# Feed-forward rows: scaling moved from ScalarE and GpSimd to VectorE

**Trace summary.** The page is one execution under the profiler, slowest core; times in us unless marked ns, Lnnn a source line. Parts: engine busy times, 40 slices in busy tenths (PEclk is TensorE's granted clock), DMA queues, the critical chain, the costliest instruction groups (busy, mean ns, idle before and its releaser), DMA issues.

```text
span 813.4 us, 12386 instructions
## 1 busy us (share of the span) xinstructions
PE 731.3 (90%) x3928; PEld 596.2 (73%) x3928; DVE 692.5 (85%) x1857; ACT 340.1 (42%) x593; POOL 217.5 (27%) x194
## 2 busy tenths in 40 slices
PE   7999997979979797997979899797988979799973
PEld 6878886868768686886868678686867868687751
DVE  4899979798897979979797997979799797978897
ACT  4423442534434353443535444253444425344351
POOL 0011024060421506033050603305060230605115
PEclk9999999999999999999999999999999999999997
DMA  7210101111020110202011020111102011100102
GB/s 261 104 53 1 53 1 52 52 52 52 0 103 0 52 52 25 78 0 78 25 52 52 0 103 0 55 48 52 52 0 103 0 52 52 52 0 1 53 0 104
DMA packets 20081, 39.08 MB, mean 48 GB/s; under 512 B 992, under 2 KB 1120, under 8 KB 20064
## 3 DMA queue, kind: packets, MB, share of 16 engines
q1 hardware_dynamic: 20064, 38.87, 13.6%
HBM read 22.09 MB, written 16.78 MB: 48 GB/s over the span
## 4 chain that ended last, share of the span: by engine, by line
PE 54%; DVE 36%; issue 7%; ACT 1%; DVEq 1%; DMA 1%; SPq 0%; POOL 0%
PE ring L306 35%; PE gram L402 11%; DVE ae L824 7%; DVE st L691 4%; DVE hT_lo L679 3%; DVE y_lo L679 3%; DVE ae L840 2%; DVE ae L801 2%; DVE deg L831 2%; PE ring L437 2%; PE ring L333 2%; DVE coef L838 2%; DVE ae L818 1%; PE ring L354 1%; DVE kmat L842 1%
## 5 line engine op out<-in xcount | busy, mean ns | idle before, releaser
L529 ACT ACTIVATE y_hi<-ring 128x512 fp32r<-128x512 f32 x130 | 77.8, 600 | 162.3 <-PE ring L306 159.4
L306 PE MATMUL ring<-wvo_hi,hT_lo 128*128 128x512 f32 x256 | 101.9, 398 | 0.0
L306 PE MATMUL ring<-wvo_hi,hT_hi 128*128 128x512 f32 x256 | 100.9, 394 | 0.9 <-DVE y_lo L679 0.9
L306 PE MATMUL ring<-wvo_lo,hT_hi 128*128 128x512 f32 x256 | 101.1, 395 | 0.0
L1022 POOL TENSOR_TENSOR rstd<-ve,minus_half 128x4 f32<-128x4 f32 x16 | 16.2, 1012 | 313.3 <-DVE ve L697 313.3
L679 DVE TENSOR_TENSOR y_lo<-ring,y_hi 128x512 fp32r<-128x512 f32 x130 | 84.5, 682 | 7.9 <-ACT y_hi L529 7.7
L1041 POOL TENSOR_TENSOR rstd<-ve,minus_half 128x2 f32<-128x2 f32 x32 | 22.4, 701 | 222.2 <-DVE ve L697 222.2
L1032 POOL TENSOR_TENSOR y<-y,x 128x512 f32<-128x512 f32 x60 | 80.0, 1333 | 4.7
L1030 POOL TENSOR_TENSOR y<-y,rhs_scale 128x512 f32<-128x512 f32 x60 | 79.4, 1323 | 0.0
L402 PE MATMUL gram<-y_lo,hT_hi 128*128 128x256 f32 x256 | 72.3, 283 | 0.0
L402 PE MATMUL gram<-y_hi,hT_hi 128*128 128x256 f32 x256 | 72.3, 283 | 0.0
(11 more groups left out here) (150 smaller groups left out, 1779.4 us busy)
## 6 DMA issues: line engine op xcount, KB each, us to landing
xr<-in_x_dram SPq DMA_DIRECT2D x16, 1024.0 KB, 5.3
out_dram<-y SPq DMA_DIRECT2D x15, 1024.0 KB, 4.3
xr<-in_L_gnn_W_lang_dram SPq DMA_DIRECT2D x4, 256.0 KB, 5.6
y<-in_L_gnn_W_O_dram SPq DMA_DIRECT2D x1, 1024.0 KB, 8.1
xr<-in_L_gnn_W_grav_dram SPq DMA_DIRECT2D x1, 1024.0 KB, 10.3
x<-in_L_gnn_W_V_dram SPq DMA_DIRECT2D x1, 1024.0 KB, 13.7
y<-in_L_ffn_rhs_dram SPq DMA_DIRECT2D x1, 1024.0 KB, 8.3
out_dram<-xr SPq DMA_DIRECT2D x4, 256.0 KB, 2.1
```

The source lines that it names most:

```text
L306: mm = nc.tensor.matmul(dst, lhs(a, k), rhs(b, k), start=(n == 0), stop=(n == last))
L529: return nc.scalar.activation(dst, src, ACT.Copy)
```

**Starting point.**

- median of three runs: 816.77 us (814.37 to 817.42)
- the profiled execution: span 813.4 us; of its own time only the span is on record
- busy, share of the span: PE 90%, DVE 85%, ACT 42%, POOL 27%
- chain that ended last: PE 54%, DVE 36%, issue 7%, ACT 1%, POOL 0%
- mean granted TensorE clock: 0.964

**Reference program.**

```python
def _L0_ffn_ref(lhs, rhs):
    lhs_scale = _absmax_scale(lhs, (2,))      # one per row
    rhs_scale = _absmax_scale(rhs, (0,))      # one per column
    q_lhs = jnp.clip(jnp.round(lhs / lhs_scale), -INT8_MAX, INT8_MAX).astype(jnp.int8)
    q_rhs = jnp.clip(jnp.round(rhs / rhs_scale), -INT8_MAX, INT8_MAX).astype(jnp.int8)
    acc = jax.lax.dot_general(q_lhs, q_rhs, (((2,), (0,)), ((), ())), preferred_element_type=jnp.int32)
    return acc.astype(jnp.float32) * lhs_scale * rhs_scale

x = x + _L0_gnn_ref(_layernorm(x), adj, W_lang, W_grav, W_V, W_O, gate_logit, log_sigma)
x = x + _L0_ffn_ref(_layernorm(x), ffn_rhs)
```

**Modification.** The four feed-forward row blocks of a step are read from PSUM by VectorE, with one scalar_tensor_tensor that multiplies by the row scale and by rhs_scale. They stand at the end of VectorE's program for a step, behind the last hT_lo. ScalarE's ffn_rows and GpSimd's multiplication go. In the last step VectorE's rows stand between x1_rows and scales. The four row blocks of the very last tile were already made in this way (L1002).

```diff
-            def ffn_rows(t, half):                                  # ScalarE
-                for g in (2 * half, 2 * half + 1):
-                    act.wait_ge(ffn_done, G * t + g + 1)
-                    nc.scalar.activation(y[:, g, :], bank("ffn", g)[:], ACT.Copy, scale=q_scale_of(t)[:, g:g + 1]).then_inc(ffn_out, 1)
...
-                if prev:
-                    ffn_rows(t, 0)
-                    ffn_rows(t, 1)
...
             for half in range(2):
                 center(LAST, half)
-                ffn_rows(LAST - 1, half)
...
+            def ffn_rows(t, g):                                     # VectorE
+
+                dve.wait_ge(ffn_done, G * t + g + 1)
+                nc.vector.scalar_tensor_tensor(y[:, g, :], bank("ffn", g)[:], q_scale_of(t)[:, g:g + 1], rhs_scale[:],
+                                               ALU.mult, ALU.mult).then_inc(ffn_out, 1)
...
                 hT_lo_chunk(i + 1, C - 1)
+                if prev:
+                    for g in range(G):
+                        ffn_rows(t, g)
...
             for half in range(2):
                 x1_rows(last, half)
+            for g in range(G):
+                ffn_rows(t, g)
             for half in range(2):
                 scales(last, half)
...
                 for g in range(G):                                  # GpSimd, y_rows
                     pool.wait_ge(ffn_out, G * t + g + 1)
-                    nc.gpsimd.tensor_tensor(y[:, g, :], y[:, g, :], rhs_scale[:], ALU.mult).then_inc(ffn_scaled, 1)
-                    pool.wait_ge(ffn_scaled, G * t + g + 1)
                     nc.gpsimd.tensor_tensor(y[:, g, :], y[:, g, :], x1[:, g, :], ALU.add).then_inc(y_ready, 1)
```

More of the change, by code:

```diff
@@ L188, in adj_gnn_ffn_kernel @@
         qscale_ready, qinv_ready, qmul_ready, qround_ready, q_ready = (sem(n) for n in ("qscale_ready", "qinv_ready", "qmul_ready", "qround_ready", "q_ready"))
-        ffn_out, ffn_scaled, y_ready, last_y_ready, stored = (sem(n) for n in ("ffn_out", "ffn_scaled", "y_ready", "last_y_ready", "stored"))
+        ffn_out, y_ready, last_y_ready, stored = (sem(n) for n in ("ffn_out", "y_ready", "last_y_ready", "stored"))
         def rows(ap):
```

**Forecast.** The loop was taken as bound by a TensorE stretch followed by a VectorE stretch ending in kmat. Rows +2.8 and passes -3.5 gave -0.7 us for 14 iterations, about -10, plus about -3 at the end: 803 us, range 791 to 818.

**Effect.** New time over old: 0.9597, so faster.

With the change the kernel takes 782.84 us, median of four runs (782.3 to 784.05), against 817.1 us for the kernel before in the same comparison (814.37 to 818.25): ratio 0.9597, 95% interval 0.9574 to 0.962, so 4% faster. The forecast was 803 us with a range of 791 to 818: the direction was right, the gain two and a half times as large as forecast.

What follows compares the result with a forecast made beforehand.

Steps and rivals of the forecast that it cites:

- Where it acts: Loop period: a TensorE stretch, then a VectorE stretch from last hT_lo to kmat; taking rows off ScalarE alone brings nothing.
- The cost of the rows: VectorE stretch, right after the last hT_lo: four rows at about 0.70 us add 2.8 us an iteration.
- The passes: VectorE stretch beside GpSimd, four passes fewer: L824 about -2 us, deg -0.9, coef about -0.6, together -3.5 an iteration.
- The sum of the prediction: Each of 14 iterations: +2.8 - 3.5 = -0.7 us, about -10 us.
- The end of the kernel: Last stage: 5.3 us of passes taken away against 2.8 us of rows added, about -3 us.
- The slower rival: VectorE stretch: four remaining passes still hold most L824s; +1.3 us an iteration, about 835 us; slower by over 0.5%: 0.14.

**Why the prediction had the direction right and the size wrong.**

The main cause of the measured outcome: GpSimd's eight elementwise passes a step held up VectorE operations that stand on the way to kmat, the mixed edge matrix for which TensorE waits, and four of the eight are gone. The operations held are the gravity edges (four 128x128 products per step of the exponentials and the edge mask) and two small products of the mix, deg and coef. With GpSimd's multiplications left out and nothing else changed, the kernel took 744.55 us, 71 less than before. With the rows moved to VectorE and the multiplications kept, it took 850.1 us, 34.5 more. The sum of the two, -36.6 us, is close to the change's -34.3 us. In a step of the changed kernel it is -3.95 us for the operations that GpSimd held, +2.63 for the rows and -0.73 for TensorE's clock, where the step as a whole is 2.06 us shorter.

- *Where it acts.* The prediction said that a step is a TensorE stretch and then a VectorE stretch that ends in kmat, and that relieving ScalarE brings nothing by itself. Both held: the waits for kmat went from 58.3 us to 4.0, and the kernel with the rows moved and the multiplications kept was slower.
- *The cost of the rows.* Forecast +2.8 us a step. In the trace the next operations begin 2.63 us later, and the runs give 2.51 to 2.76 us. Right.
- *The passes, the term that was too small.* Forecast was -3.5 us a step: -2 for the gravity edges, -0.9 for deg, -0.6 for coef. The mechanism was right, the first gravity edge still held (1.27 us) and the other three free (0.28 us). But the stretch from the first gravity edge to kmat went from 8.00 to 4.05 us: 2.30 for the gravity edges, 0.95 for deg and 0.70 for coef, 3.95 in all, so the sum lacked 0.45 us here. Most of the 0.45 us lies with the edges. The prediction went by the mean of all 64, 998 ns, but the first four and the last four meet no pass and take 0.28 to 0.29 us; the 48 of the twelve steps took 1103 ns on average.
- *The step that failed: TensorE's clock, for which the sum had no term.* The sum of the prediction gave -0.7 us a step, and -2.06 was measured. Of the 1.36 us between them 0.73 are the clock's, which the prediction left out without a word, 0.45 the passes' and 0.17 the rows'. Before, each wait of about 4.3 us for kmat was followed by about 3 us at a granted clock of 0.50 (1.2 GHz). When matmuls that do nothing useful kept TensorE busy in that wait, in the kernel before, the clock stayed at 1.00 and a step took 0.81 us less; the whole kernel took 807.86 us instead of 815.63. The stretch in which TensorE works, from kmat to VectorE's last hT_lo, fell from 28.65 to 27.77 us there, to 27.77 as well with the multiplications left out, and to 27.92 in the changed kernel (27.75 to 27.78 in its steps that follow a step at full clock). So the clock's part is shown on the kernel before; no run held the changed kernel's clock down, and for that kernel it rests on this agreement of lengths. The Trainium skill, page "TensorE: Matmul & The Clock Gate", section "What's actually happening", tells of an idle TensorE whose clock is throttled to 1.2 GHz and released by activity; the trace before agrees (0.50 after 4.27 us of waiting, 1.00 again 3 us later).
- *The worth of the passes and the clock together.* With either kernel the four passes are worth more than the 3.95 us that VectorE gets back, 4.82 us a step without the new rows and 4.57 with them, because without the long wait TensorE's stretch gets shorter too.
- *The end of the kernel.* Forecast -3 us for the last stage; from the fourteenth kmat to the end it was 106.5 us before and 100.2 us after, 6.2 less, of which the forecast had 3.7 (its -0.7 for that step and the -3). The largest piece is the step from the fourteenth kmat to the fifteenth, 46.24 to 41.83 us. There VectorE has no statistics to do and, before, waited 1.94 us for TensorE ahead of the norms and 1.09 us for ScalarE behind them, so that the rows fell into these waits: from the last hT_lo to the first gravity edge it took 9.87 us before and 9.85 after. The step's gain is then 3.65 us from the first gravity edge to kmat and 0.76 us from kmat to the last hT_lo.
- *The slower rival.* The prediction's way to 835 us was that the four remaining passes still hold most gravity edges. They don't: the passes end at 403.91, and the second edge starts at 403.99. Their mean fell from 998 to 498 ns.

Added up over the kernel, twelve steps of -2.06 us are -24.8 us, the end from the fourteenth kmat on is -6.2 us and the beginning -0.3 us, together the 31.3 us between the two spans.

What held the VectorE operations is described by the Trainium skill, page "SBUF — State Buffer", section "SBUF: two separate sides": a VectorE operation with two SBUF inputs needs a port pair that it shares with GpSimd, when GpSimd reads SBUF too, and whichever starts first has it for the whole instruction. The trace agrees: gravity edges with both inputs in SBUF took 1.27 to 1.40 us beside a pass of 1.33, and 0.28 us beside none. The language edges, products of the same shape but with one input in PSUM, took 0.28 us in the midst of the eight passes.

**What to carry to other kernels.**

When an elementwise pass leaves GpSimd, look at which VectorE operations stand beside it and how much longer than their free siblings they take: the small ones (128x8 in 1.1 us, 0.17 when free) and the repeated ones add up, and if they end a wait of TensorE, what they get back counts in full: here 3.95 us a step for four passes that took 5.3 us of GpSimd's time. Price a shortened TensorE wait with what TensorE does behind it, too: here matmuls at half clock cost a further 0.8 us a step, which filler in the wait gave back. The work that moves to VectorE is paid in full where VectorE ends the wait, and cost nothing in the one step where it was waiting itself, the one behind the fourteenth kmat.

**What the runs showed of the hardware.**

A TensorE wait of 2.2 us was also followed by half clock, but not always. In the changed kernel TensorE waits thirteen times for rr, the inverse norms that GpSimd makes from VectorE's sums of squares. These waits are alike (2.2 us), and of the twelve steps from kmat to kmat five show a mean granted clock of 0.96 and seven 1.00. In one of the five (us of the stretch, busy us and instructions of PE, PEld, DVE, ACT and POOL, granted clock, DMA share, GB/s; TensorE began again at 444.71):

```profile
444.00:445.00 1.00, 0.29 (x3) 0.32 (x4) 1.00 (x3) 0.00 (x0) 1.00 (x2) 1.00 0.00 0
445.00:446.00 1.00, 1.00 (x8) 1.00 (x6) 1.00 (x2) 0.00 (x0) 1.00 (x2) 0.51 0.00 0
446.00:447.00 1.00, 1.00 (x4) 0.82 (x3) 1.00 (x2) 0.60 (x2) 1.00 (x1) 0.50 0.00 0
447.00:448.00 1.00, 1.00 (x4) 0.79 (x3) 1.00 (x10) 0.91 (x3) 1.00 (x2) 0.50 0.00 0
```

It costs little there, and only later: the steps that follow one of the five take 45.99 to 46.04 us, and the six that are known to follow a step at full clock 45.64 to 45.72. A half clock ahead of kmat thus cost about 0.3 us, since TensorE otherwise waits up to 0.6 us for kmat, while the one behind kmat in the kernel before cost 0.8.
